# A third PSUM bank for the hidden layer of an MLP stage, taken from two banks that gate logits and prefix sums held

## The chip, the cores and the metric

The kernel runs on one core of one Trainium2 chip. The metric is the device time of one execution in microseconds (us), from the first instruction to the last and what lies around them. The engines are PE (TensorE), DVE (VectorE), ACT (ScalarE), POOL (GpSimd) and SP (SyncE, which only issues transfers here).

## What is computed

The reference is one transformer block over 16 sequences of 512 tokens with 256 features, float32 in and out:

```python
x = x + ga * attn_block(h)           # windowed attention, a linear scan, and an MLP inside
    # its last lines: h = layernorm(x); x = x + gelu(h @ W1 + b1) @ W2 + b2      (256 -> 1024 -> 256)
h = layernorm(x) * (1 + cb) + sb
x = x + gb * moe(h)                  # gate = h @ gate_w, top 2 of 8 experts, softmax of the two, SwiGLU experts
```

The kernel does it in three phases: the mixer (attention and scan, up to 790 us of the profiled execution), the MLP together with the gate and the sorting of tokens into the queues of their experts (790 to 1236 us), and the experts (from 1236 us on). The change lies in the middle phase alone.

## The kernel before

**The phase `mlp` (L1169)** works through 16 blocks `b` of 512 tokens, one sequence each. The first four bodies and the last are written out, the others are a loop. Every float32 product is split in a high and a low float16 part, and a product is three matmuls (`hi_lo_products`, L132). Every engine has its own program in a fixed order, tied to the others by counting semaphores; nothing is planned at run time.

PE, block b (`body`, L1378):

- `hidden(b, c)` (L1325) for c = 0 to 7: six matmuls of 128x512 each into a bank of `pj`, the first layer's chunk c. After c = 0 comes `prefix(b-3)` (L1365), the running counts of tokens per expert, into bank `pp`.
- `transpose_x(b+1)` (L1315): eight transposes of the next block's normalised rows, four into each bank of `pj`.
- `transpose_rows(b-2)` (L1345): sixteen transposes into `pt`.
- `project(b, t)` (L1335) for t = 0 to 3: the second layer, 25 matmuls of 128x256 each into `po`. The first of them waits chunk by chunk for the low parts (`low_done`), chunks 0 to 3 from POOL and 4 to 7 from DVE. After t = 1 comes `gate(b-2)` (L1356), 24 small matmuls, into bank `pg`.

ACT, block b (L1430): a tanh of block b-3 (`weigh`), then for every c the Gelu of `pj` into `hid` (L1441, four buffers) and, one chunk behind, its high part (L1445); at c = 1 and c = 2 it issues two stores (`store_rows`, and `store_x2` of block b-1, which waits for POOL's `x2`). Then `x_parts(b+1)` (L1408) takes the transposes out of `pj`, `copy_rows` takes `pt`, and two pieces of expert weights are converted.

DVE, block b (L1578): `place(b-3)` (L1537; it reads the prefix sums at L1548 and L1550, steps 14 and 15 of its counter `route`), `moments_x2(b-1)`, `deviations`, the low parts of chunks 4 to 7 (L1592), `scale_x2`, `low_x(b+1)`, then `add_x1(b, t)` (L1576), which takes `po`, for t = 0 to 3 with `shift_x2`, `split_rows` (L1505) and `choose(b-2)` (L1513; its first step reads the gate logits) between them, and the low parts of the expert weights (L1610).

POOL, block b (L1646): the low parts of chunks 0 to 3 (L1649), eight indirect sends of block b-3's entries (L1804), then `residual(b)` (L1637): for each t two operations (L1642, L1644) behind `add_x1(b, t)`.

PSUM has eight banks. Before the change they are two of `pj` (used in turn by c, and one for each half of the transposes), two of `po`, two of `pt`, one `pg` and one `pp`. Three waits order them for PE: `hidden(b, c)` from c = 2 on waits for the Gelu of chunk c-2, `transpose_x(b)` waits for all eight Gelus of the block before, and `gate(a)` waits until `choose(a-1)` has read the logits.

Of the kernel before, what the change touches and what calls it, by code (L numbers as in the profile page):

```python
# [20 lines left out]
ACT = mybir.ActivationFunctionType  # L21
# [7 lines left out]
P = 128  # L29
# [102 lines left out]
def hi_lo_products(pe, out, lhs, rhs, start, stop):  # L132

    pe.matmul(out, lhs[0], rhs[0], start=start, stop=False)  # L134
    pe.matmul(out, lhs[0], rhs[1], start=False, stop=False)  # L135
    return pe.matmul(out, lhs[1], rhs[0], start=False, stop=stop)  # L136
# [1028 lines left out]
HB = 4  # L1165
# [3 lines left out]
def mlp(nc, din, w, x_w, scratch, out, NB, keep, capacity, ahead):  # L1169
# [4 lines left out]
    with ExitStack() as ctx:  # L1174
        m = Memory(nc, ctx, "mlp_")
# [9 lines left out]
        hid = m.sb("hid", [P, HB, L])  # L1185
# [19 lines left out]
        picked = m.sb("picked", [P, TT * 2, E])  # L1205
        slotf = m.sb("slotf", [P, TT * 2])
        iota8 = m.sb("iota8", [P, E])
        pj = m.ps("pj", [P, 2, 512])
        po = m.ps("po", [P, 2, 512])
        pt = m.ps("pt", [P, 2, 1024], F16)  # L1210
        pg = m.ps("pg", [P, 512])
        pp = m.ps("pp", [P, 512])
        base = keep["base"]

        n1_in, n1_out, x1_out = keep["n1_in"], keep["n1_out"], keep["x1_out"]
# [9 lines left out]
        hid_mm, hid_f = m.counter("hid_mm", FMC), m.counter("hid_f", FMC)  # L1225
# [16 lines left out]
        route = m.counter("route", ROUTE)  # L1242
# [5 lines left out]
        def loop(eng, body):  # L1248

            for b in range(4):  # L1250
                body(b, min(b, 3), False)
            with eng.Fori(4, NB - 1) as b:
                body(b, 3, False)
            body(NB - 1, 3, True)


        def low_done(eng, b, c):

            if c < 0:
                b, c = b - 1, c + FMC  # L1260
            on_pool = len([q for q in POOLED if q <= c])
            sig, n = (hid_lo_pool, on_pool) if c in POOLED else (hid_lo, c + 1 - on_pool)
            eng.wait_ge(sig.sem, sig.at(b, n))

        def half(ap, t):
            return ap[:, t % 2, 0:D]

        def rows_of(ap, b):
            return ap[bass.ds(b, 1), :, :].rearrange("a (t p) d -> p (a t) d", p=P)

# [42 lines left out]
        @block.tensor  # L1313
        def _(pe):
            def transpose_x(b):  # L1315
                for k in range(KD):
                    if k == 0:
                        pe.wait_ge(n1_in.sem, n1_in.at(b + 1, 0))
                        pe.wait_ge(hid_f.sem, hid_f.at(b, 0))
                    for t in range(TT):  # L1320
                        last = pe.transpose(pj[:, k, t * P:(t + 1) * P], nrm[:, t, k * P:(k + 1) * P],
                                            w["identf"][:])
                    last.then_inc(xT_mm.sem, 1)

            def hidden(b, c):  # L1325
                if c == 0:
                    pe.wait_ge(xT_lo.sem, xT_lo.at(b, 2))
                if c >= 2:
                    pe.wait_ge(hid_f.sem, hid_f.at(b, c - 1))
                for k in range(KD):  # L1330
                    last = hi_lo_products(pe, pj[:, c % 2, :], [a[:, k, c * P:(c + 1) * P] for a in w["w1"]],
                                          [a[:, k, :] for a in xT], k == 0, k == KD - 1)
                last.then_inc(hid_mm.sem, 1)

            def project(b, t):  # L1335
                pe.wait_ge(out_sb.sem, out_sb.at(b, t - 1))
                for c in range(FMC):
                    if t == 0:
                        low_done(pe, b, c)
                    hi_lo_products(pe, half(po, t), [a[:, c, t * P:(t + 1) * P] for a in hd],  # L1340
                                   [a[:, c, :] for a in w["w2"]], c == 0, False)
                pe.matmul(half(po, t), w["ones"][:], w["b23"][:], start=False, stop=True
                          ).then_inc(out_mm.sem, 1)

            def transpose_rows(a):  # L1345
                pe.wait_ge(row_lo.sem, row_lo.at(a, 1))
                for u in range(2):
                    for t in (2 * u, 2 * u + 1):
                        for i in range(2):
                            for k in range(KD):  # L1350
                                at = ((t % 2) * 4 + i * 2 + k) * P
                                last = pe.transpose(pt[:, u, at:at + P], rows[:, t, i, k * P:(k + 1) * P],
                                                    w["identh"][:])
                    last.then_inc(hT_mm.sem, 1)

            def gate(a):  # L1356
                pe.wait_ge(hT_sb.sem, hT_sb.at(a, 2))
                pe.wait_ge(route.sem, route.at(a - 1, 1))
                for t in range(TT):
                    for k in range(KD):  # L1360
                        last = hi_lo_products(pe, pg[:, t * E:(t + 1) * E], [hT[:, t, i * 2 + k, :] for i in range(2)],
                                              [g[:, k, :] for g in w["gate"]], k == 0, k == KD - 1)
                last.then_inc(gate_mm.sem, 1)

            def prefix(a):  # L1365

                pe.wait_ge(route.sem, route.at(a, 12))
                flat = mem[:].rearrange("p t e -> p (t e)")
                pe.matmul(pp[:, 0:TT * E], w["before"][:], flat, start=True, stop=False)
                for t in range(1, TT):  # L1370
                    pe.matmul(pp[:, t * E:TT * E], w["ones"][:], flat[:, 0:(TT - t) * E], start=False,
                              stop=(t == TT - 1))
                for t in range(TT):
                    last = pe.matmul(pp[:, TT * E:TT * E + E], w["ones"][:], mem[:, t, :], start=(t == 0),
                                     stop=(t == TT - 1))
                last.then_inc(prefix_mm.sem, 1)

            def body(b, behind, last):  # L1378
                for c in range(FMC):
                    hidden(b, c)  # L1380
                    if behind >= 3 and c == 0:
                        prefix(b - 3)
                if not last:
                    transpose_x(b + 1)
                if behind >= 2:
                    transpose_rows(b - 2)
                for t in range(TT):
                    project(b, t)
                    if behind >= 2 and t == 1:
                        gate(b - 2)  # L1390

            transpose_x(0)
            loop(pe, body)
            prefix(NB - 3)
            for a in (NB - 2, NB - 1):
                transpose_rows(a)
                gate(a)
                prefix(a)

        @block.scalar  # L1400
        def _(act):
# [15 lines left out]
            def weigh(a):  # L1417
                act.wait_ge(route.sem, route.at(a, 13))
                act.activation(gap[:], gap[:], ACT.Tanh, scale=0.5).then_inc(gapped.sem, 1)

            def store_rows(a):
                act.wait_ge(row_lo.sem, row_lo.at(a, 1))
                act.dma_start(token_rows(scratch["xs"], a, 0, D), rows[:].bitcast(F32).rearrange(
                    "p t i d -> p t (i d)")).then_inc(row_out.sem, 16)
# [5 lines left out]
            def body(b, behind, last):  # L1430
                if behind >= 3:
                    weigh(b - 3)
                for c in range(FMC + 1):
                    if behind >= 2 and c == 1:
                        store_rows(b - 2)
                    if behind >= 1 and c == 2:
                        store_x2(b - 1)
                    if c < FMC:
                        act.wait_ge(hid_mm.sem, hid_mm.at(b, c + 1))
                        low_done(act, b, c - HB)  # L1440
                        act.activation(hid[:, c % HB, :], pj[:, c % 2, :], ACT.Gelu, bias=w["mb1"][:, c:c + 1]  # L1441
                                       ).then_inc(hid_f.sem, 1)
                    if c > 0:
                        act.wait_ge(hid_f.sem, hid_f.at(b, c))
                        act.copy(hd[0][:, c - 1, :], hid[:, (c - 1) % HB, :]).then_inc(hid_hi.sem, 1)  # L1445
                if not last:
                    x_parts(b + 1)
                if behind >= 2:
                    copy_rows(b - 2)
                act.wait_ge(piece_in.sem, piece_in.at(b, 32))  # L1450
                for _, area, places in piece(b):
                    act.copy(places[0], area).then_inc(piece_hi.sem, 1)
# [753 lines left out]
```

## Time and profile before

| | us |
|---|---|
| median of 3 runs | 1850.15 |
| lowest, highest of these | 1847.6, 1857.65 |
| the profiled execution's own time | 1838.65 |
| its span, first to last instruction | 1836.9 |
| PE busy in the span | 1668.2 (91%) |
| DVE, POOL, ACT busy | 1370.2, 1046.1, 936.7 |
| granted TensorE clock, mean | 0.975 |

The profiled execution is 11.5 us below the median of the runs. Busy time is summed over three phases with different limits; the rows further down are of the MLP phase. In a row of the timeline, the first number is the start in us from the span's start, the second the time from there to the end of the last instruction merged into the row; x4 means four instructions; the brackets give how long the engine stood idle before it and what ended that.

### The profile page before, as it was taken

The numbers are of one execution on the slowest core, as the hardware profiler recorded it, in microseconds if no ns is written. First come the engines' busy times: TensorE is split into PE (matmuls) and PEld (weight loads), VectorE is DVE, ScalarE is ACT, GpSimd is POOL, SyncE is SP. The second block draws the span as 40 slices with busy tenths as digits, with TensorE's granted clock in tenths as the row PEclk, the third lists the DMA queues.
The fourth block names the chain that finished last, engine by engine and source line by source line (L and its number), as shares of the span: only waits on it lengthen the run. The fifth ranks groups of instructions, "written<-read, shape, count | busy, mean of one in ns | idle before, by whom it ended". The sixth has DMA issues, their size and how long they took to land. (4 is left out here: it accounts for less than half of the span.)

```text
span 1836.9 us, 64266 instructions
## 1 busy us (share of the span) xinstructions
PE 1668.2 (91%) x22568; PEld 1283.6 (70%) x22569; DVE 1370.2 (75%) x3187; ACT 936.7 (51%) x1756; POOL 1046.1 (57%) x1332
## 2 busy tenths in 40 slices
PE   5899999999999999889999999938999999999997
PEld 2666666666666666656666666636888888888886
DVE  7788888878888778658898889874666666666665
ACT  3355555555555555445665556614555555555553
POOL 5443333333333333345888888866766666666664
PEclk8899999999999999999999999969999999999998
DMA  5333333333333332335545445534876666766774
GB/s 163 94 97 97 97 97 97 97 97 97 97 97 97 97 97 80 91 113 175 154 149 166 127 139 150 153 87 84 137 131 130 130 127 127 134 125 129 135 128 68
DMA packets 248427, 215.57 MB, mean 117 GB/s; under 512 B 116148, under 2 KB 225143, under 8 KB 248112
## 3 DMA queue, kind: packets, MB, share of 16 engines
q1 hardware_dynamic: 194480, 138.35, 29.5%
q0 software_dynamic: 35904, 55.99, 16.2%
q10 hardware_dynamic: 17856, 18.37, 3.0%
q8 instruction: 161, 2.64, 0.6%
q14 instruction: 26, 0.21, 0.1%
HBM read 108.61 MB, written 62.12 MB: 93 GB/s over the span
## 5 line engine op out<-in xcount | busy, mean ns | idle before, releaser
L2064 POOL DMA_INDIRECT out<-experts_y,lead_entry x142 | 231.3, 1629 | 153.6 <-DVE experts_y L2042 126.5
L1985 ACT ACTIVATE experts_g<-experts_pg,x_b 128x256 f32<-128x256 f32 x284 | 119.0, 470 | 217.9 <-PE experts_pv L136 213.9
L888 ACT ACTIVATE mixer_prob<-mixer_sc 128x1024 f32<-128x1024 f32 x128 | 130.9, 1023 | 178.1 <-PE mixer_sc L723 178.1
L2007 DVE TENSOR_SCALAR experts_v<-experts_v 128x512 f32<-128x512 f32 x142 | 64.0, 451 | 174.4 <-ACT experts_v L1985 174.4
L1014 DVE TENSOR_REDUCE w_mx<-mixer_sc 128x8 bf16<-128x1024 f32 x128 | 156.0, 1219 | 37.6 <-PE mixer_sc L695 36.9
L1795 POOL DMA_INDIRECT lead_rows<-scratch_xs,lead_entry x142 | 153.3, 1080 | 50.1 <-issue 42.4
L1804 POOL DMA_INDIRECT scratch_queue<-lead_sends,lead_slot x128 | 152.9, 1195 | 43.6 <-issue 32.8
L134 PE MATMUL experts_pg<-lead_xT,x_w 128*128 128x256 f16 x568 | 156.6, 276 | 19.2 <-issue 9.4
L134 PE MATMUL experts_py<-x_w,experts_hh 128*128 x568 | 155.7, 274 | 2.0 <-DVE experts_hl L2019 2.0
L1143 POOL TENSOR_TENSOR mixer_oTl<-mixer_on,mixer_oTh 128x128 f16<-128x128 f32 x128 | 54.2, 433 | 181.3 <-ACT mixer_oTh L898 181.0
L135 PE MATMUL experts_pg<-lead_xT,x_w 128*128 128x256 f16 x568 | 156.2, 275 | 0.0
L136 PE MATMUL experts_pg<-lead_xT,x_w 128*128 128x256 f16 x568 | 156.1, 275 | 0.0
L134 PE MATMUL experts_pv<-lead_xT,x_w 128*128 128x256 f16 x568 | 155.7, 274 | 0.0
L135 PE MATMUL experts_pv<-lead_xT,x_w 128*128 128x256 f16 x568 | 155.7, 274 | 0.0
L136 PE MATMUL experts_pv<-lead_xT,x_w 128*128 128x256 f16 x568 | 155.7, 274 | 0.0
L136 PE MATMUL experts_py<-x_w,experts_hl 128*128 x568 | 155.6, 274 | 0.0
L135 PE MATMUL experts_py<-x_w,experts_hh 128*128 x568 | 155.6, 274 | 0.0
L134 PE MATMUL mlp_po<-w_w_hi,lead_rows 128*128 128x256 f16 x512 | 139.5, 273 | 0.3 <-DVE lead_rows L1592 0.2
L136 PE MATMUL mlp_po<-w_w_hi,lead_rows 128*128 128x256 f16 x512 | 139.5, 273 | 0.0
L135 PE MATMUL mlp_po<-w_w_lo,lead_rows 128*128 128x256 f16 x512 | 139.5, 272 | 0.0
L723 PE MATMUL mixer_sc<-mixer_Qh,w_Kz 64*128 64x128 f16 x2048 | 131.3, 217 | 2.1 <-issue 2.1
L1985 ACT ACTIVATE experts_v<-experts_pv,x_b 128x256 f32<-128x256 f32 x284 | 119.1, 479 | 0.0
(380 smaller groups left out, 5357.1 us busy)
## 6 DMA issues: line engine op xcount, KB each, us to landing
w_V<-w_V SPq DMA_DIRECT2D x48, 256.0 KB, 4.5
w_Kz<-mixer_Kt SPq DMA_DIRECT2D x128, 64.0 KB, 2.4
mixer_hres<-mixer_h SPq DMA_DIRECT2D x16, 512.0 KB, 3.2
scratch_xs<-scratch_mod SPq DMA_DIRECT2D x64, 128.0 KB, 4.6
scratch_x<-w_x SPq DMA_DIRECT2D x16, 512.0 KB, 2.8
scratch_n<-w_x SPq DMA_DIRECT2D x32, 256.0 KB, 2.1
w_nrm<-scratch_n SPq DMA_DIRECT2D x16, 512.0 KB, 4.8
mlp_stage<-in_x_w SPq DMA_DIRECT2D x16, 512.0 KB, 4.1
```

Of the source, the lines that this page charges most:

```text
L134: pe.matmul(out, lhs[0], rhs[0], start=start, stop=False)
L135: pe.matmul(out, lhs[0], rhs[1], start=False, stop=False)
L136: return pe.matmul(out, lhs[1], rhs[0], start=False, stop=stop)
L723: last = pe.matmul(sc[:, 2 + h, at:at + P], Kz[half_rows(h), j, i, c, keys], queries(q, h, c, n), start=False, stop=(c + j == 2 and i == 1))
L888: act.activation(prob[:, n % 2, :].rearrange("p (c j) -> p c j", c=2), sc[:, 2:4, :], ACT.Exp, scale=SCALE).then_inc(exped.sem, 1)
L1014: dve.tensor_reduce(mx[:, s % 2, :].rearrange("p (h r) -> p h r", h=2)[:, :, 0:4], sc[:, 0:2, :].rearrange("p h (j k) -> p h j k", j=4), A ...
L1143: pool.tensor_tensor(oTl[:, :, tok], on[:, n % 4, :, :], oTh[:, :, tok], ALU.subtract).then_inc(oT_lo.sem, 1)
L1795: pool.indirect_dma_start(out=self.rows[:, s, t, :], out_offset=None, in_=self.scratch["xs"][0:n_rows, :] if n_rows else self.scratch["xs" ...
L1804: pool.indirect_dma_start(out=self.scratch["queue"], out_offset=bass.IndirectOffsetOnAxis(ap=self.slot[:, q, 2 * t + k:2 * t + k + 1], axi ...
L1985: act.activation(dst[:, q, f * ROWS:(f + 1) * ROWS], bank[:, q, f * ROWS:(f + 1) * ROWS], fn, bias=x["b1"][:, bass.ds(e, 1), bias + 2 * q ...
L2007: dve.tensor_scalar(v[:, q, :], v[:, q, :], -8.0, 10.0, ALU.max, ALU.min).then_inc(v_cut.sem, 1)
L2064: pool.indirect_dma_start(out=out, out_offset=bass.IndirectOffsetOnAxis(ap=entry[:, s, t, 0:1].bitcast(I32), axis=0), in_=y[:, s % 2, t, : ...
```

## The change

`pj` gets three banks; `hidden(b, c)` uses bank (c + 1) mod 3 and waits, from c = 3 on, for the Gelu of chunk c-3. `transpose_x(b)` still uses banks 0 and 1; its first half now waits for the Gelu of chunk 5 of the block before, its second half for that of chunk 6. The gate logits and the prefix sums become the two halves of one bank `pr`, and `gate(a)` waits until `place(a-1)` has read the prefix sums (step 15 of `route`) instead of until `choose(a-1)` has read the logits (step 1). No operation on data is added or taken away.

```diff
-        pj = m.ps("pj", [P, 2, 512])
+        pj = m.ps("pj", [P, 3, 512])
...
-        pg = m.ps("pg", [P, 512])
-        pp = m.ps("pp", [P, 512])
+        pr = m.ps("pr", [P, 2, 256])
+        pg, pp = pr[:, 0, :], pr[:, 1, :]
...
+        def hidden_bank(c):
+            return pj[:, (c + 1) % 3, :]
...
             def transpose_x(b):
                     if k == 0:
                         pe.wait_ge(n1_in.sem, n1_in.at(b + 1, 0))
-                        pe.wait_ge(hid_f.sem, hid_f.at(b, 0))
+                    if not (isinstance(b, int) and b == 0):
+                        pe.wait_ge(hid_f.sem, hid_f.at(b, k - 2))
...
             def hidden(b, c):
-                if c >= 2:
-                    pe.wait_ge(hid_f.sem, hid_f.at(b, c - 1))
+                if c >= 3:
+                    pe.wait_ge(hid_f.sem, hid_f.at(b, c - 2))
                 for k in range(KD):
-                    last = hi_lo_products(pe, pj[:, c % 2, :], ...
+                    last = hi_lo_products(pe, hidden_bank(c), ...
...
             def gate(a):
-                pe.wait_ge(route.sem, route.at(a - 1, 1))
+                pe.wait_ge(route.sem, route.at(a - 1, 15))
...
-                        act.activation(hid[:, c % HB, :], pj[:, c % 2, :], ACT.Gelu, ...
+                        act.activation(hid[:, c % HB, :], hidden_bank(c), ACT.Gelu, ...
```

## Rows read from the trace of the kernel before

**Rows 1.** The page: busy us (share of the span) xinstructions of each engine.

```profile
PE 1668.2 (91%) x22568; PEld 1283.6 (70%) x22569; DVE 1370.2 (75%) x3187; ACT 936.7 (51%) x1756; POOL 1046.1 (57%) x1332
```

**Rows 2.** Waits, 885 to 1205 us: waiter <- releaser: us, times, longest.

```profile
DVE mlp_xb L1576 <- PE mlp_po L1342: 13.9, 15, 1.1
...
POOL mlp_xb L1642 <- DVE mlp_xb L1576: 9.9, 13, 1.1
PE mlp_pj L134 <- ACT mlp_hid L1441: 9.6, 12, 1.0
```

**Rows 3.** Waits of PE alone, 800 to 1190 us; columns as above.

```profile
PE mlp_pj L1321 <- ACT mlp_hid L1441: 12.9, 15, 0.9
```

**Rows 4.** Timeline of PE, 1001 to 1009 us (block 8).

```profile
1001.16 0.38 PE L136 MATMUL mlp_pj<-lead_xT,w_w_lo 128*128 128x512 f16 x1
...
1002.50 0.39 PE L134 MATMUL mlp_pj<-lead_xT,w_w_hi 128*128 128x512 f16 x1 [0.96 <-ACT mlp_hid L1441]
...
1007.26 0.38 PE L135 MATMUL mlp_pj<-lead_xT,w_w_hi 128*128 128x512 f16 x1
1007.48 0.38 PE L136 MATMUL mlp_pj<-lead_xT,w_w_lo 128*128 128x512 f16 x1
1008.71 1.09 PE L1321 MATMUL mlp_pj<-w_identf,w_nrm 128*128 128x128 f32 x8 [0.86 <-ACT mlp_hid L1441]
```

**Rows 5.** Timeline of ACT, the same block: Gelus of chunks 2, 3 and 7.

```profile
1001.76 0.69 ACT L1441 ACTIVATE mlp_hid<-mlp_pj,w_mb 128x512 f32<-128x512 f32 x1 [1.50 <-PE mlp_pj L136]
...
1002.86 0.69 ACT L1441 ACTIVATE mlp_hid<-mlp_pj,w_mb 128x512 f32<-128x512 f32 x1
...
1007.97 0.69 ACT L1441 ACTIVATE mlp_hid<-mlp_pj,w_mb 128x512 f32<-128x512 f32 x1
```

**Rows 6.** Timeline of DVE, block 2 (first row) and blocks 7 to 9.

```profile
865.07 0.42 DVE L1576 TENSOR_TENSOR mlp_xb<-mlp_po,mlp_xb 128x256 f32<-128x256 f32 x1 [0.44 <-PE mlp_po L1342]
...
993.47 0.42 DVE L1576 TENSOR_TENSOR mlp_xb<-mlp_po,mlp_xb 128x256 f32<-128x256 f32 x1 [1.05 <-PE mlp_po L1342]
...
1008.89 2.55 DVE L1592 TENSOR_TENSOR lead_rows<-mlp_hid,lead_rows 128x512 f16<-128x512 f32 x4
...
1017.25 1.23 DVE L1511 TENSOR_TENSOR mlp_rows<-mlp_h,mlp_rows 128x1024 f16<-128x1024 f32 x1
1019.53 0.42 DVE L1576 TENSOR_TENSOR mlp_xb<-mlp_po,mlp_xb 128x256 f32<-128x256 f32 x1 [1.05 <-PE mlp_po L1342]
...
1045.30 0.42 DVE L1576 TENSOR_TENSOR mlp_xb<-mlp_po,mlp_xb 128x256 f32<-128x256 f32 x1 [1.05 <-PE mlp_po L1342]
```

**Rows 7.** Tile of the gate logits, block 8: ns min/median/max, first and last start us.

```profile
L136 PE MATMUL mlp_pg<-w_gate_hi,mlp_hT x8: 166/166/167, 1016.0 to 1016.6; 128*128 128x8 f16 x8
```

**Rows 8.** Timeline of POOL, blocks 6 to 8: residual t = 3, and seventh sends.

```profile
972.15 1.64 POOL L1642 TENSOR_TENSOR mlp_xb<-mlp_xb,mlp_ga 128x256 f32<-128x256 f32 x1 [1.15 <-DVE mlp_xb L1576]
...
989.30 1.97 POOL L1804 DMA_INDIRECT scratch_queue<-lead_sends,lead_slot  x1 [0.31 <-issue]
...
998.22 1.64 POOL L1642 TENSOR_TENSOR mlp_xb<-mlp_xb,mlp_ga 128x256 f32<-128x256 f32 x1 [0.44 <-DVE mlp_xb L1576]
...
1015.36 1.21 POOL L1804 DMA_INDIRECT scratch_queue<-lead_sends,lead_slot  x1 [0.30 <-issue]
...
1023.98 1.64 POOL L1642 TENSOR_TENSOR mlp_xb<-mlp_xb,mlp_ga 128x256 f32<-128x256 f32 x1 [1.15 <-DVE mlp_xb L1576]
```

**Rows 9.** Timeline of PE, end of the phase: the first matmul of gate(14).

```profile
1206.43 0.18 PE L134 MATMUL mlp_pg<-w_gate_hi,mlp_hT 128*128 128x8 f16 x1 [1.90 <-ACT mlp_hT L1405]
```

**Rows 10.** Timeline of DVE there: second read of prefix(13), first read of gate(14).

```profile
1207.33 0.16 DVE L1550 TENSOR_TENSOR w_base<-w_base,mlp_pp 128x8 f32<-128x8 f32 x1
...
1213.08 0.17 DVE L1524 COPY mlp_lg<-mlp_pg 128x32 f32<-128x32 f32 x1
```

**Rows 11.** Windows: us, busy of PE, PEld, DVE, ACT, POOL (instructions), clock, DMA, GB/s.

```profile
905.10:1164.50 259.40, 242.60 (x2042) 168.58 (x2042) 229.37 (x691) 153.11 (x251) 215.37 (x201) 1.00 0.51 147
1199.60:1236.00 36.40, 8.20 (x130) 6.89 (x127) 27.43 (x135) 4.47 (x7) 22.16 (x23) 0.61 0.42 104
```

More of the change, by code:

```diff
@@ L1327, in hidden @@
                     pe.wait_ge(xT_lo.sem, xT_lo.at(b, 2))
-                if c >= 2:
-                    pe.wait_ge(hid_f.sem, hid_f.at(b, c - 1))
+                if c >= 3:
+                    pe.wait_ge(hid_f.sem, hid_f.at(b, c - 2))
                 for k in range(KD):
-                    last = hi_lo_products(pe, pj[:, c % 2, :], [a[:, k, c * P:(c + 1) * P] for a in w["w1"]],
+                    last = hi_lo_products(pe, hidden_bank(c), [a[:, k, c * P:(c + 1) * P] for a in w["w1"]],
                                           [a[:, k, :] for a in xT], k == 0, k == KD - 1)
@@ L1440, in body @@
                         low_done(act, b, c - HB)
-                        act.activation(hid[:, c % HB, :], pj[:, c % 2, :], ACT.Gelu, bias=w["mb1"][:, c:c + 1]
+                        act.activation(hid[:, c % HB, :], hidden_bank(c), ACT.Gelu, bias=w["mb1"][:, c:c + 1]
                                        ).then_inc(hid_f.sem, 1)
```

## Prediction, before the change was run

> **What bounds the kernel now.** I read the page first, then the waits of the MLP phase, then the timeline of one block on each engine. PE is busy for 91% of the span [rows 1], an average over three phases, so it says little about a change in one of them. In the waits of the middle phase, in block 4 and later PE stops twice a block for a Gelu: twelve times in `hidden` (9.6 us in all, [rows 2]) and, with the first blocks, fifteen times before `transpose_x` (12.9 us, [rows 3]). The timeline of one block shows where: chunk 4 of the hidden layer starts 1.34 us after the last matmul of chunk 3, and the transposes start 1.23 us after the last matmul of chunk 7 [rows 4]. Matmuls that wait for nothing follow each other at 0.22 us [rows 4], so these places lose 1.12 and 1.01 us; that is about 0.16 more for each than the idle time in the brackets, which counts from a modelled end. Chunk 4 waits since the Gelu of chunk 2 comes late (it starts at 1001.76 [rows 5], behind two stores on ACT's queue), the transposes since the Gelu of chunk 7 has to end, 1007.97 + 0.69 = 1008.66 [rows 5].
>
> But a block is a ring of four engines. DVE takes PE's product at t = 2 and waits for it in each of the blocks 3 to 15, 13.9 us together, 1.05 us in a block [rows 2, 6]; for the rest of the block it waits next to nothing. POOL waits for DVE at its t = 3 once a block, 9.9 us together [rows 2], in some blocks 1.15 us and in others 0.44 us [rows 8]. What PE wins beyond these waits is lost again in DVE or POOL.
>
> **What the change removes.** Work: nothing. Waits of PE: both kinds above. With three banks chunk 4 needs the Gelu of chunk 1. I run block 8 again with the ACT pace of its own rows: Gelus that have their input follow each other at 1002.86 - 1001.76 = 1.10 us [rows 5], and six matmuls take 1.29 us. Chunk 4 starts at 1001.38 rather than 1002.50. Chunk 5 starts at 1002.67 and needs the Gelu of chunk 2, ready at 1001.76 + 0.69 = 1002.45. Chunk 6 starts at 1003.96 and needs that of chunk 3, ready at 1003.55. Chunk 7 ends at 1006.55. The Gelus of chunks 5 and 6 end at about 1005.75 and 1006.85; the halves of the transposes ask for them at 1006.55 and, 0.47 us on, at 1007.02. So nothing stops PE here, though the last margin is only 0.2 us. PE's own gain: 15 x 1.02 = 15.3 us at the transposes and 9.6 + 12 x 0.16 = 11.5 us in `hidden`, 26.8 us together.
>
> **What of it reaches the end.** Blocks 0 and 1 have no gate and no sends, and PE sets their pace: 2 x 1.01 us come through. In block 2 DVE has 0.44 us of waiting left at t = 2 [rows 6]: 0.4. That makes 2.5 us. For blocks 3 to 15 I take PE's wins as more than enough (2.1 us a block) and ask for the other engines.
>
> DVE first. Between 1019.53 and 1045.30 it has 25.77 us, between 993.47 and 1019.53 26.06 us [rows 6]; without the wait of 1.05 its own work takes 24.72 and 25.01 us. After its last low part (1008.89 + 2.55 = 1011.44) it reaches the end of `split_rows` at 1017.25 + 1.23 = 1018.48 [rows 6], 7.04 us later. PE, from that low part, has the last four matmuls of `project(0)` (0.44), `project(1)`, the gate and `project(2)`. A `project` is 25 matmuls at half the width, 25 x 0.11 = 2.7 us, the gate's 24 matmuls take 0.6 [rows 7]: 6.5 us and some 0.3 of handing over. So DVE, not PE, is late at t = 2, by about 0.2 us. DVE alone would let 13.9 us through, 16.4 with the first blocks.
>
> POOL next. It goes from one t = 3 to the next in 25.76 us with a wait of 1.15, and in 26.07 us with a wait of 0.44 [rows 8]: its own ring (low parts, eight sends, residual, and the way back through ACT's Gelu) takes 24.6 us in a short block and 25.6 us in a long one. The long one has slower sends, 1.97 us against 1.21 for the seventh [rows 8]. If POOL can't be late, only its waits come through: 9.9 + 2.5 = 12.4 us. It can be late a little: its result goes to a store and to DVE's statistics, and at the end of the phase one block's lag, some 0.6 us, stays hidden. **Sum: 12.4 + 0.6 = 13 us.** The bounds of this term are 8.1 (all blocks long) and 16.4 (POOL never late); I stay near POOL's row as both rings must fit in the same block.
>
> **The other edits.** `gate(a)` now waits for `place(a-1)`. Queued behind it on PE are the gate's own matmuls and `project` t = 2 and 3. Within the loop it costs nothing, by the order alone: gate comes after `project(b, 0)`, that needs the low parts of chunk 7, and DVE makes these after `place` has read the prefix sums. Only at the end of the phase can it bite: gate(14) starts at 1206.43 [rows 9], the reads end at 1207.33 + 0.16 [rows 10], so it is 1.1 us later; but its reader comes at 1213.08 [rows 10], and these 5.6 us cover it. Were the cover gone, it would cost 1.1 us once. The second wait of `transpose_x` adds one instruction to PE's queue in 15 blocks. The trace doesn't show its like; between nothing and the 0.22 us of a matmul, 0 to 3.3 us. I take nothing, for the sequencer meets it while the first half's transposes run. The prefix sums will be the next late thing on PE: PE reaches them sooner and has to wait for `choose`. That is at most the 1.05 us by which PE gets ahead, and PE has that to spare.
>
> Durations are from the profiled execution, 1838.65 us for a span of 1836.9 (the table above); with 13 us less it would take 1825.6. The median of the runs stands 11.5 us higher; the same step from 1850.15 gives 1837.
>
> **Rivals.**
> - *All blocks are long.* DVE and POOL disturb each other: the same POOL operation takes 1.64 us at t = 3 under DVE's weight work [rows 8], and the seventh send has its two lengths. In the new ring `choose` and the residual lie fully on each other. Then each block wins 0.44: 13 x 0.44 + 2.5 = 8.2 us, 1842. Chance 0.15. The Trainium skill, "SBUF — State Buffer", section "Who interferes with whom", has it that DVE and GpSimd share one pair of ports, locked for a whole instruction; by that rule overlap costs a whole instruction, and the sum would be nearer this rival's. The two lengths of the send agree with it.
> - *POOL falls behind* (slower). If POOL lags DVE by more than one send with its gap (1.21 + 0.30 = 1.5 us [rows 8]), further sends fall under DVE's long operations and take 0.76 more each (1.97 - 1.21). One such send makes the ring 25.63 + 0.76 = 26.39 us against 25.92 now, 13 x 0.47 - 2.5 = 3.6 us slower (1854); two make it 27.15, 13.5 us slower (1864). It decides itself where POOL no longer waits at t = 3. Against it: a long block's POOL is late by 0.6 us only, and the next short one takes that back. Chance 0.08.
> - *POOL is never late* and DVE alone bounds: 16.4 us, 1834. Chance 0.10, inside my range.
> - *PE sets the pace*, DVE's small operations shrinking out of POOL's way: 26.8 us, 1823. Against it: DVE's own work of 24.7 us and more. Chance 0.04.
> - *The change does nothing that shows*: the wait moves whole to the prefix sums or to the first `project`, 1850. For it: three rings within 1 us of each other; against it: DVE stands idle for 1.05 us in every block. Chance 0.09.
> - *The clock.* It was 1.00 in the loop, the 2.4 GHz level, despite these stops, and 0.61 where PE worked 8.2 of 36.4 us [rows 11]. PE gets fewer stops, so I see no fall. The Trainium skill, "TensorE: Matmul & The Clock Gate", section "A second HAM failure mode: psum-queue depth-cycling", warns that cycling through banks can make the clock oscillate, by short stops between groups; the rows show such stops without it. Were it so for a whole hidden layer, its 10.3 us would double, 165 us in all. Chance 0.02.
>
> **How the numbers follow.** My forecast has the remaining 0.52. A change of 0.5%, 9.3 us, is about what a measurement of this kernel can tell. Faster by more: nearly all of the forecast (0.46), DVE's and PE's cases (0.14) and a part of the long blocks (0.04), 0.64. Slower by more: 0.02 for the clock and 0.07 for POOL falling behind with two or more sends. The rest, 0.27, is within. The range goes from 1830 (POOL never late, and some 4 us of the spread of the runs, 1847.6 to 1857.65) to 1852 (nothing shows, with some spread).
>
> **What would show it.** Right: the two waits for a Gelu leave PE's list or shrink below 0.2 us; DVE's wait at t = 2 falls from 1.05 us to near nothing; POOL's at t = 3 too; a block takes 24.7 to 25.2 us; PE waits instead for `choose` before the prefix sums and for low parts in `project(b, 0)`. The phase from 885 to 1205 us is 10 us shorter and the experts' is as long as before. Wrong: DVE still waits 1 us a block for PE (then the third bank didn't free PE); a Gelu wait at chunk 5 or at the second half of the transposes; sends that grew (POOL falling behind); a granted clock below 1.00 in the loop.

## The result, and the profile after

The changed kernel takes 1839.52 us (median of 20 runs, 1832.6 to 1845.77), the kernel before on the same chips 1847.52 us (20 runs). The ratio is 0.9959, 95% interval 0.9944 to 0.9974: 7.6 us less, between 4.8 and 10.3. The forecast was 13 us less, 1837 us from a median of 1850.15.

| us | before | after |
|---|---|---|
| span of the profiled execution | 1836.9 | 1836.0 |
| first transposes to first matmul of the experts | 445.44 | 438.15 |
| of it: first matmul of `hidden` (4.08 us behind the first transposes in both) to POOL's t = 3 of block 3 | 99.73 | 97.45 |
| from there to POOL's t = 3 of block 15 | 309.97 | 304.72 |
| from there to the experts | 31.66 | 31.90 |
| experts | 600.84 | 600.73 |
| mean length of blocks 4 to 14 (transposes to transposes) | 25.94 | 25.44 |

The spans differ by 0.9 us only since the mixer, which nothing touches, took 6.5 us longer in this execution (the MLP phase starts at 797.12 instead of 790.62). The phase itself is 7.3 us shorter, which agrees with the 7.6 us from the ratio of the runs. All line numbers behind the edit stand 4 higher than before.

From the waits of the kernel after, 885 to 1205 us (waiter, releaser, us in all, times, longest), against [rows 2, 3]:

```profile
PE mlp_pj L134 <- ACT mlp_hid L1445: 3.2, 2, 1.6
POOL mlp_xb L1646 <- DVE mlp_xb L1580: 2.5, 5, 0.8
PE mlp_po L134 <- DVE lead_rows L1596: 2.1, 9, 0.9
PE mlp_pr L1373 <- DVE mlp_mem L1537: 1.7, 2, 0.9
DVE mlp_xb L1580 <- PE mlp_po L1346: 1.1, 1, 1.1
```

PE's wait before the transposes is gone from the list. That of `hidden` is down from 12 times to 2, DVE's for PE from 13.9 us to 1.1, POOL's for DVE from 9.9 to 2.5. The waits the bank was meant to remove are removed. What the list can't show is an engine that is slower while it works. So I went on to POOL's timeline of one block, beside DVE's.

POOL, kernel after, sends of block 7 and low parts of block 8:

```profile
985.26 1.18 POOL L1808 DMA_INDIRECT scratch_queue<-lead_sends,lead_slot  x1 [0.30 <-issue]
986.74 1.50 POOL L1808 DMA_INDIRECT scratch_queue<-lead_sends,lead_slot  x1 [0.30 <-issue]
988.54 2.48 POOL L1808 DMA_INDIRECT scratch_queue<-lead_sends,lead_slot  x1 [0.30 <-issue]
991.33 1.84 POOL L1808 DMA_INDIRECT scratch_queue<-lead_sends,lead_slot  x1 [0.30 <-issue]
993.47 1.67 POOL L1808 DMA_INDIRECT scratch_queue<-lead_sends,lead_slot  x1 [0.31 <-issue]
995.44 0.96 POOL L1808 DMA_INDIRECT scratch_queue<-lead_sends,lead_slot  x1 [0.30 <-issue]
...
1005.75 3.39 POOL L1653 TENSOR_TENSOR lead_rows<-mlp_hid,lead_rows 128x512 f16<-128x512 f32 x3 [0.91 <-ACT lead_rows L1449]
```

DVE, kernel after, at the same times:

```profile
985.52 1.89 DVE L1596 TENSOR_TENSOR lead_rows<-mlp_hid,lead_rows 128x512 f16<-128x512 f32 x3
987.32 1.67 DVE L1500 SCALAR_TENSOR_TENSOR mlp_h<-mlp_x,mlp_mv,mlp_shsc 128x256 f32<-128x256 f32 x4
988.91 1.28 DVE L1573 TENSOR_TENSOR lead_xT<-lead_rows,lead_xT 128x512 f16<-128x512 f32 x2
990.11 0.42 DVE L1580 TENSOR_TENSOR mlp_xb<-mlp_po,mlp_xb 128x256 f32<-128x256 f32 x1
...
992.36 0.68 DVE L1513 CAST mlp_rows<-mlp_h 128x1024 f16<-128x1024 f32 x1
993.08 1.23 DVE L1515 TENSOR_TENSOR mlp_rows<-mlp_h,mlp_rows 128x1024 f16<-128x1024 f32 x1
...
1008.09 1.08 DVE L119 TENSOR_SCALAR mlp_rs<-mlp_ve 128x4 int32<-128x4 int32 x1
```

The same send takes 0.96 us or 2.48. Three of the stretched ones end at one distance behind an operation of DVE: 986.74 + 1.50 = 988.24 is 0.83 behind the end of the low parts (985.52 + 1.89), 991.02 is 0.83 behind the end of `low_x` (988.91 + 1.28), 995.14 is 0.83 behind the end of `split_rows` (993.08 + 1.23). The 1.84 ends behind another operation at another distance: 993.17 is 0.13 behind the end of DVE's cast (992.36 + 0.68), the first half of `split_rows`. Of the 49 sends over 1.1 us from 885 to 1205 us, 40 end 0.83 to 0.84 us behind a DVE operation whose inputs both lie in SBUF and the other nine 0.12 us behind a cast, all eight of 1.83 or 1.84 us among them. The forecast's long seventh send of 1.97 us [rows 8] was of this kind too; the cast beside it in the kernel before:

```profile
990.48 0.68 DVE L1509 CAST mlp_rows<-mlp_h 128x1024 f16<-128x1024 f32 x1
```

It ends at 991.16, the send at 989.30 + 1.97 = 991.27. And it goes both ways: DVE's L119, an operation on 128x4 numbers, takes 1.08 us and ends at 1009.17, 0.03 behind POOL's low parts (1005.75 + 3.39). POOL's eight sends of a block add up to 9.1, 10.4 or 11.6 us after, in blocks 4 to 14, against 9.3 or 10.5 before; the 11.6, with the send of 2.48, is new, and its two blocks are 26.6 us long where the others are 24.8 to 25.4.

Groups of the kernel after and then of the kernel before, 905 to 1164.5 us (count | busy us, mean ns):

```profile
L1808 POOL DMA_INDIRECT scratch_queue<-lead_sends,lead_slot x83 | 105.5, 1271 | 23.6 <-issue 20.6 <-DVE mlp_h L1500 2.4
...
L119 DVE TENSOR_SCALAR mlp_rs<-mlp_ve 128x4 int32<-128x4 int32 x11 | 11.9, 1081 | 0.4
...
L1537 DVE TENSOR_TENSOR mlp_mem<-mlp_oh 128x32 bf16<-128x32 f32 x10 | 5.8, 583 | 1.5
```

```profile
L1804 POOL DMA_INDIRECT scratch_queue<-lead_sends,lead_slot x81 | 99.8, 1233 | 23.2 <-issue 19.8 <-DVE mlp_h L1496 3.0
...
L119 DVE TENSOR_SCALAR mlp_rs<-mlp_ve 128x4 int32<-128x4 int32 x10 | 9.7, 974 | 0.3
...
L1533 DVE TENSOR_TENSOR mlp_mem<-mlp_oh 128x32 bf16<-128x32 f32 x10 | 3.5, 346 | 1.5
```

The end of the phase and the loop's clock, kernel after, against [rows 9, 10, 11] (PE, DVE, window):

```profile
1206.60 0.17 PE L134 MATMUL mlp_pr<-w_gate_hi,mlp_hT 128*128 128x8 f16 x1 [3.09 <-DVE w_base L1554]
...
1206.29 0.16 DVE L1554 TENSOR_TENSOR w_base<-w_base,mlp_pr 128x8 f32<-128x8 f32 x1
...
1212.04 0.17 DVE L1528 COPY mlp_lg<-mlp_pr 128x32 f32<-128x32 f32 x1
...
905.10:1164.50 259.40, 251.79 (x2085) 169.75 (x2084) 239.93 (x708) 153.76 (x259) 221.88 (x205) 1.00 0.53 154
```

gate(14) now waits 3.09 us for the prefix sums to be read, and its reader still comes 5.4 us later. The granted clock of the loop is 1.00 (the 2.4 GHz level), as before.

### The profile page after: what moved, and what is told of

It reads as the page before. It is cut to its first block and busy times, and to the rows that moved or that the text cites. A ratio compares the mean times of both kernels' runs of the same rounds, so it can differ in the third digit from the quotient of the medians.

```text
span 1836.0 us, 64265 instructions
## 1 busy us (share of the span) xinstructions
PE 1680.5 (92%) x22568; PEld 1286.5 (70%) x22569; DVE 1380.2 (75%) x3187; ACT 931.9 (51%) x1756; POOL 1046.1 (57%) x1332
## 5 line engine op out<-in xcount | busy, mean ns | idle before, releaser
L1799 POOL DMA_INDIRECT lead_rows<-scratch_xs,lead_entry x142 | 152.0, 1070 | 49.5 <-issue 42.4
```

Of the source, the lines that this page charges most:

```text
L1799: pool.indirect_dma_start(out=self.rows[:, s, t, :], out_offset=None, in_=self.scratch["xs"][0:n_rows, :] if n_rows else self.scratch["xs" ...
```

## The experiments

Theory A runs through all of them: POOL's ring (low parts, sends, residual, and back through ACT) sets the pace of the changed kernel's blocks, so that PE's win comes through as far as POOL has slack. The other letters stand for rivals. Ratios are to the kernel before on the same chip; "block" is the mean length of blocks 4 to 14 and "phase" the MLP phase, both of the one profiled execution; "send" is the mean of one send in 905 to 1164.5 us.

| run | median us | ratio, 95% interval | phase us | block us | send ns |
|---|---|---|---|---|---|
| kernel before | 1847.52 | 1 | 445.44 | 25.94 | 1233 |
| the change | 1839.52 | 0.9959 (0.9944 to 0.9974) | 438.15 | 25.44 | 1271 |
| e1_hidden_only | 1848.71 | 0.9998 (0.9979 to 1.0017) | 442.98 | 25.58 | 1227 |
| e2_transposes_only | 1847.15 | 0.9975 (0.9957 to 0.9994) | 445.66 | 26.18 | 1325 |
| e3_light_pool | 1824.56 | 0.9872 (0.9845 to 0.9898) | 424.46 | 24.59 | 1245 |
| e4_light_dve | 1837.30 | 0.9922 (0.9894 to 0.9951) | 433.85 | 25.07 | 1252 |
| e5_before_light_pool | 1833.58 | 0.9916 (0.9896 to 0.9935) | 431.41 | 24.93 | 1229 |
| e6_shared_bank_only | 1853.11 | 1.0006 (0.9984 to 1.0028) | 447.65 | 26.15 | 1298 |
| e7_cast_on_act | 1842.02 | 0.9950 (0.9935 to 0.9966) | 442.49 | 25.88 | 1229 |
| e8_cast_on_act_three_pooled | 1823.43 | 0.9857 (0.9835 to 0.9880) | 424.83 | 24.41 | 1086 |
| e9_three_pooled | 1835.09 | 0.9890 (0.9864 to 0.9916) | 430.64 | 24.77 | 1095 |
| e10_two_banks_rebalanced | 1852.57 | 1.0006 (0.9986 to 1.0026) | 451.50 | 26.25 | 1038 |
| e11_before_three_pooled | 1850.55 | 0.9982 (0.9962 to 1.0002) | 443.89 | 25.66 | 1070 |
| e12_light_split | 1841.83 | 0.9922 (0.9882 to 0.9961) | 435.52 | 25.18 | 1232 |

**Each wait of PE alone.** From the changed kernel, the transposes wait for all Gelus again:

```diff
-                    if not (isinstance(b, int) and b == 0):
-                        pe.wait_ge(hid_f.sem, hid_f.at(b, k - 2))
+                    if k == 0 and not (isinstance(b, int) and b == 0):
+                        pe.wait_ge(hid_f.sem, hid_f.at(b, 0))
```

> Theory A (POOL's ring, stretched by DVE, bounds a block once PE no longer waits): PE is offered about 1 us in each of the blocks 4 to 15 and POOL takes only some 0.45 us of it a block, so this half alone brings nearly the whole of the gain of these blocks: 4 to 6 us less than the kernel before, against 7.6 for the whole change; block 5 to 14 near 25.5 us. Theory B (PE still sets the pace, the halves add up): 11.5 of the 26.8 us offered, so 3.3 us less, blocks near 25.7 us.

Or `hidden` waits for the chunk before last again:

```diff
-                if c >= 3:
-                    pe.wait_ge(hid_f.sem, hid_f.at(b, c - 2))
+                if c >= 2:
+                    pe.wait_ge(hid_f.sem, hid_f.at(b, c - 1))
```

> Theory A (POOL's ring bounds): about 1 us is offered to PE in each block, POOL takes 0.45 of it, and the first three blocks give their 2.3 us as well: 6 to 8 us less than the kernel before, as much as the whole change. Theory B (PE sets the pace, the halves add up): 15.3 of 26.8 us offered, so 4.3 us less.

Both missed theory A's times, 4 to 6 and 6 to 8 us: they brought 0 and 4.6, though the block of the first, 25.58, is near the 25.5 of theory A. The second came to theory B's 4.3. B falls only with the lighter POOL below, for which it gave no gain. From the waits of the first run, then of the second, 885 to 1205 us:

```profile
PE mlp_pj L1325 <- ACT mlp_hid L1445: 13.0, 11, 1.4
DVE mlp_xb L1580 <- PE mlp_po L1346: 8.1, 13, 1.0
POOL mlp_xb L1646 <- DVE mlp_xb L1580: 7.6, 12, 1.1
```

```profile
PE mlp_pj L134 <- ACT mlp_hid L1445: 17.2, 12, 2.0
DVE mlp_xb L1580 <- PE mlp_po L1346: 2.7, 7, 1.0
POOL mlp_xb L1646 <- DVE mlp_xb L1580: 2.3, 2, 1.1
```

Removing one of PE's waits lengthens the other (17.2 us against 9.6 in `hidden` before; 13.0 against 9.4 before the transposes in the same stretch). In the second run POOL has hardly a wait left, its sends grow to 1325 ns, and two blocks take over 28 us: the rival by which POOL falls behind, though not as a net loss of time. The parts are 0 and 4.6 us against 7.6 together; with some 3.5 us of uncertainty on each, the runs don't show whether they add up.

**A lighter POOL, a lighter DVE.** From the changed kernel, and in e5 from the kernel before, POOL's multiplication by `ga` is left out; in e4 DVE takes one Newton step instead of three:

```diff
-                    pool.tensor_tensor(xb[:, t, :], xb[:, t, :], ga[:, 0, :], ALU.mult).then_inc(x2_gated.sem, 1)
-                    pool.wait_ge(x2_gated.sem, x2_gated.at(b, t + 1))
```

```diff
-ROOT = 13
+ROOT = 7
...
-    for _ in range(3):
+    for _ in range(1):
```

> The changed kernel without POOL's multiplication by ga in the residual: it leaves out that factor, so x2 is xb + x, and POOL has four operations of 0.72 to 1.7 us less in each block. Theory A (POOL's ring bounds): the blocks shorten from 25.5 us to DVE's own 24.5 to 24.9, 8 to 12 us below the changed kernel, 15 to 20 us below the kernel before. Theory C (DVE's own work bounds already): within 2 us of the changed kernel. Theory B (PE sets the pace): within 2 us too.

> The changed kernel with one Newton step in place of three in the MLP phase's inverse root: it leaves out six small operations of DVE, 1.2 us in each block. Theory A (POOL's ring bounds): DVE gets idle time and the time stays within 3 us of the changed kernel. Theory C (DVE's own work bounds): 1.2 us in 13 blocks, 12 to 16 us below the changed kernel.

> The kernel before the change without POOL's multiplication by ga (x2 is xb + x, the factor is left out). Theory A (ring of POOL and DVE): POOL's result at t = 3 comes about 1 us sooner, so the Gelu of chunk 2 too, and PE's wait before chunk 4 goes; its wait before the transposes stays. Blocks 24.7 to 25.1 us instead of 25.9, 10 to 14 us below the kernel before; the third bank is then worth the remaining 8 to 12 us, more than the 7.6 it brought with the heavy POOL. If POOL's lighter work alone made the 23.7 us of the changed kernel without the multiplication, the time here is 20 us or more below the kernel before.

The lighter POOL took 0.85 us off a block and 16 us off the changed kernel (ratio 0.9872 against 0.9959), more than the 8 to 12 of theory A. POOL waits for DVE again, and DVE hardly for PE. From the waits of e3 and then of e5, 885 to 1205 us:

```profile
POOL mlp_x L1646 <- DVE mlp_xb L1580: 21.3, 13, 2.2
DVE mlp_xb L1580 <- PE mlp_po L1346: 1.6, 2, 1.0
```

```profile
DVE mlp_xb L1576 <- PE mlp_po L1342: 15.7, 23, 1.1
PE mlp_pj L1321 <- ACT mlp_hid L1441: 10.3, 12, 0.9
```

The lighter DVE, 1.2 us of work less, took 0.37 off a block and, by the ratios, 7 us off the changed kernel: neither theory A's 3 nor theory C's 12 to 16. So POOL's side bounds the changed kernel, as theory A has it, though not wholly: DVE's work counts for a third of its size. In e5 the kernel before, made light, keeps PE's wait before the transposes, but the one in `hidden` is gone from its list: that wait came from POOL's `x2`, behind which ACT's Gelu of chunk 2 stands. Between e5 and e3 the third bank is worth 8 us (0.9916 to 0.9872, some 6 us either way; 7 us in the phase). That is no more than with the heavy POOL, so a lighter POOL alone wasn't shown to make the bank worth more: DVE's wait fell by 14.1 us from e5 to e3, and the block by only 0.34.

**The shared bank and the gate's wait alone**, from the kernel before:

```diff
-        pg = m.ps("pg", [P, 512])
-        pp = m.ps("pp", [P, 512])
+        pr = m.ps("pr", [P, 2, 256])
+        pg, pp = pr[:, 0, :], pr[:, 1, :]
...
-                pe.wait_ge(route.sem, route.at(a - 1, 1))
+                pe.wait_ge(route.sem, route.at(a - 1, 15))
```

> The kernel before the change, with gate logits and prefix sums in one bank and the gate's wait for the prefix sums to be read, but two banks of pj. All theories: no cost, within 3 us of the kernel before, blocks at 25.9 us; gate(14) starts about 1 to 3 us later and its reader is not delayed. If the shared bank cost something, it is 3 us or more slower.

1.0006: no cost that can be measured. The blocks of its profiled execution are 0.2 us longer than those of the kernel before, with nothing to show for it in the ratio; a difference of that size between two blocks of the table says little.

**The stretch of the sends.** From the changed kernel, the cast of the rows' high half goes from DVE to ACT (`choose` and the add of t = 2 go ahead of `split_rows`); e8 does that and keeps only three of the four low parts on POOL:

```diff
+                act.copy(rows[:, :, 0, :], h2[:]).then_inc(row_hi.sem, 1)
...
-                dve.tensor_copy(rows[:, :, 0, :], h2[:]).then_inc(row_hi.sem, 1)
```

```diff
-POOLED = (0, 1, 2, 3)
+POOLED = (0, 1, 2)
```

> The changed kernel with the high half of the gate's rows made by ACT, which is idle there, in place of DVE's cast of 0.68 us; DVE chooses first and makes the low half after t = 2. If DVE's cast is what stretches POOL's last sends (theory A, the lock of DVE on POOL), the eight sends of a block take 9.1 to 9.4 us in all blocks instead of 9.1 to 11.6 and a block takes 24.5 to 24.9: 7 to 11 us below the changed kernel. If other operations of DVE stretch them, the sends keep 10.4 us and more in most blocks, and the time is within 4 us of the changed kernel.

> As the run before, and the low part of chunk 3 goes from POOL (1.15 us) to DVE (0.64 us). Theory A: POOL's ring loses 1.2 us, DVE's own work is what it was before (24.7 us): blocks 24.5 to 24.9 us even if some sends stay long, 8 to 12 us below the changed kernel. Theory C (DVE bounds): no gain over the run before, or 0.6 us a block more.

The cast alone brought nothing that shows: the sends of 1.83 us are gone from e7, but most blocks still had sends of 10.3 to 10.7 us, and the 2.48 came up again, in more blocks than in the changed kernel. With three low parts on POOL as well nearly every block has the same pattern, sends of 8.7 us in all, and the kernel is the fastest of the study, 26 us under the kernel before and 19 under the changed one, where theory A had 8 to 12. To see which of the two moves did it, e9 makes only the second:

> The changed kernel with three instead of four low parts of a block on POOL, the fourth on DVE; the cast of the high half stays on DVE. It tells which of the two moves made the version with both so fast. Theory A (POOL's ring of 25.4 us bounds the changed kernel): POOL's ring loses a low part of about 1.15 us and falls to 24.3; DVE gets 0.64 us more on its own 24.7 to 25.0, so DVE bounds at 25.3 to 25.6, POOL waits for DVE again at t = 3, and the time is within 4 us of the changed kernel. Theory D (DVE's longer list shortens by itself when POOL is light, since its operations are no longer stretched by POOL's): blocks of 24.6 to 25.0, 5 to 10 us below the changed kernel.

POOL of e9, block 8:

```profile
1016.14 1.15 POOL L1653 TENSOR_TENSOR lead_rows<-mlp_hid,lead_rows 128x512 f16<-128x512 f32 x1
1018.23 2.28 POOL L1653 TENSOR_TENSOR lead_rows<-mlp_hid,lead_rows 128x512 f16<-128x512 f32 x2 [0.94 <-ACT lead_rows L1449]
...
1027.47 0.96 POOL L1808 DMA_INDIRECT scratch_queue<-lead_sends,lead_slot  x1 [0.31 <-issue]
1028.74 1.23 POOL L1808 DMA_INDIRECT scratch_queue<-lead_sends,lead_slot  x1 [0.30 <-issue]
1030.27 1.22 POOL L1808 DMA_INDIRECT scratch_queue<-lead_sends,lead_slot  x1 [0.31 <-issue]
...
1038.18 1.64 POOL L1646 TENSOR_TENSOR mlp_xb<-mlp_xb,mlp_ga 128x256 f32<-128x256 f32 x1 [0.77 <-DVE mlp_xb L1580]
```

and two operations of DVE in e9, the first the subtraction of `split_rows` in block 8, the second as a group of ten blocks:

```profile
1032.22 1.63 DVE L1515 TENSOR_TENSOR mlp_rows<-mlp_h,mlp_rows 128x1024 f16<-128x1024 f32 x1
...
L119 DVE TENSOR_SCALAR mlp_rs<-mlp_ve 128x4 int32<-128x4 int32 x10 | 1.7, 170 | 0.3
```

Theory D holds and theory A's bound from DVE falls. DVE has a low part of 0.64 more, yet the block is 24.77, and the time is 13 us below the changed kernel by the ratios and 7.5 by the phase (theory D had 5 to 10). POOL's low parts end (1020.51) before DVE comes to L119, which takes 0.17 us again instead of 1.08; and the sends are over (1031.49) before the subtraction of `split_rows` starts (1032.22). One low part less changes when the two engines meet.

The bank in that setting, twice. e10 is e8 with the banks and waits of the kernel before (the first lines of it, against e8, are below), e11 the kernel before with `POOLED = (0, 1, 2)`:

```diff
-        pj = m.ps("pj", [P, 3, 512])
+        pj = m.ps("pj", [P, 2, 512])
...
```

> The version with the cast on ACT and three low parts on POOL, but with the banks and the waits of the kernel before (two for the hidden layer, one each for gate logits and prefix sums). It measures what the third bank is worth where POOL has slack. Theory A (what PE wins is passed on as far as the next engine has slack): PE's two waits come back at 1.0 us each, blocks of 25.0 to 25.4 us, 10 to 16 us above the version with three banks. Theory E (the lighter POOL and DVE alone made that version fast and the bank is worth there what it was worth in the change itself or less): 0 to 8 us above it.

> The kernel before, its banks and waits untouched, with three instead of four low parts on POOL. Against the three-bank version with three low parts on POOL it measures the third bank alone where POOL has slack, without the cast on ACT that blurred the last such pair. Theory A (what PE wins comes through as far as POOL and DVE have slack): DVE takes 0.64 us more, still waits for PE a little, and blocks are 25.6 to 26.0, the kernel 12 to 18 us above the version with three banks, so the bank is worth more here than the 0.4% of the change. Theory E (the bank is worth what it was worth in the change, the rest is the lighter POOL): 5 to 9 us above it, blocks of 25.0 to 25.4.

e10 lost 28 us to e8 (1.0006 against 0.9857), more than either theory gave. It isn't a clean measure of the bank: ACT's cast waits for DVE's rows (16.9 us, 12 times), the Gelus queued behind it are late, and with two banks PE waits for them:

```profile
PE mlp_pj L1324 <- ACT mlp_hid L1450: 22.2, 12, 2.3
...
ACT mlp_rows L1428 <- DVE mlp_h L1514: 16.9, 12, 2.9
```

e11 is the clean pair to e9. Its block is 25.66, as theory A had it, with PE's wait before the transposes back (not that in `hidden`):

```profile
POOL mlp_xb L1642 <- DVE mlp_xb L1576: 19.1, 13, 1.5
PE mlp_pj L1321 <- ACT mlp_hid L1441: 17.9, 12, 1.5
DVE mlp_xb L1576 <- PE mlp_po L1342: 12.9, 36, 0.6
```

From e11 to e9 the ratio falls from 0.9982 to 0.9890, 17 us (the two intervals together leave some 6 us either way; the phase is 13.3 us shorter). The same bank that brings 7.6 us where POOL holds four low parts brings 13 to 17 where it holds three.

**Is it the low half of `split_rows`?** From the changed kernel that subtraction is cut to 8 columns, and its half of the rows is set to zero once ahead of the loop:

```diff
-                dve.tensor_tensor(rows[:, :, 1, :], h2[:], rows[:, :, 0, :], ALU.subtract).then_inc(row_lo.sem, 1)
+                dve.tensor_tensor(rows[:, 0, 1, 0:8], h2[:, 0, 0:8], rows[:, 0, 0, 0:8], ALU.subtract).then_inc(row_lo.sem, 1)
```

> The changed kernel with the low half of the rows (the 1.23 us subtraction of split_rows on DVE) left out but for 8 columns; that half of the rows is zero. It relieves DVE by the same 1.2 us as the run with one Newton step, but of an operation that lies beside POOL's sends. Theory F (the sends beside that operation are stretched by it, so POOL's ring is long because of it): sends of a long block fall from 10.4 us by 0.7 to 1.5, blocks of 24.2 to 24.7, 12 to 20 us below the changed kernel. Theory A without F (POOL's ring has its length whatever DVE runs beside it): blocks of 25.0 to 25.4 as with one Newton step, 0 to 6 us below the changed kernel.

Theory F holds for the sends and falls for the block. POOL of e12, block 5:

```profile
940.63 1.50 POOL L1809 DMA_INDIRECT scratch_queue<-lead_sends,lead_slot  x1 [0.31 <-issue]
942.44 2.48 POOL L1809 DMA_INDIRECT scratch_queue<-lead_sends,lead_slot  x1 [0.30 <-issue]
945.22 1.83 POOL L1809 DMA_INDIRECT scratch_queue<-lead_sends,lead_slot  x1 [0.30 <-issue]
947.36 0.96 POOL L1809 DMA_INDIRECT scratch_queue<-lead_sends,lead_slot  x1 [0.31 <-issue]
```

The seventh send is back at 0.96 now that the subtraction is out of its way, and the sums of 10.4 and 11.6 us are now mostly 9.7 and 10.9. But the 1.50 and the 2.48 ahead of it stay, behind the low parts and `low_x`, and the 1.83, behind the cast. The block is 25.18, not 24.2 to 24.7, and close to the 25.07 of the run that relieved DVE by as much elsewhere. Neither of the two operations tried, the cast and this subtraction, makes POOL's ring long by itself; e9 points to the order in which the two lists meet.

## Why the prediction was right in its direction and too large in its size

**The bound, and PE's side: right.** The two waits are gone but for two stops of 1.60 us in `hidden` (3.2 us), both at chunk 5, where the prediction had put a sign of being wrong. There the Gelu of chunk 2 stands behind `store_x2`, which waits 3.43 us for POOL's `x2`, so they are POOL's lateness and not the bank's. ACT, block 8 of the kernel after:

```profile
1004.48 0.69 ACT L1445 ACTIVATE mlp_hid<-mlp_pj,w_mb 128x512 f32<-128x512 f32 x1 [3.43 <-POOL mlp_x L1648]
```

The last margin of 0.2 us, at the second half of the transposes, held in every block.

**The first blocks: right.** 2.5 us forecast, 99.73 - 97.45 = 2.3 measured.

**DVE: its wait right, its own work not.** Its wait at t = 2 fell from 13.9 us to 1.1, but blocks 3 to 15 shortened by 5.25 only. So DVE's own list, which the prediction took over at 24.72 and 25.01 us, grew by 13.9 - 1.1 - 5.25 = 7.55 us, 0.6 in each of 12 blocks; in the loop window it is busy for 239.93 us instead of 229.37 [rows 11]. Part of it is the sum in `choose`, which lies beside POOL's residual and takes 583 ns on average instead of 346.

**POOL's term was mis-sized.** This is the step that failed: "its own ring takes 24.6 us in a short block and 25.6 us in a long one", hence 9.9 + 0.6 = 10.5 us in blocks 3 to 15. They brought 309.97 - 304.72 = 5.25. The missing 5.25 is made of three parts. 2.5 us of POOL's waits stayed. The 0.6 of lag at the end didn't come (the tail is 0.24 longer). The rest, 10.5 - 2.5 - 0.6 - 5.25 = 2.15 us, is growth of POOL's own ring, 0.18 in each of 12 blocks; its sends grew by 38 ns each, 0.3 us a block. For POOL as for DVE, I took the lengths seen before as the lengths of the list. POOL's two were two of several meetings with DVE's list, and with its slack gone POOL meets it in a third way, with sends of 11.6 us.

**The rivals.** "All blocks are long" gave 8.2 us and a block of 25.5; measured were 7.6 and 25.44. (The forecast's lower bound of 8.1 is the same sum.) Its size was the best of all, in part by luck, for not every block is long: 24.8, 25.4 and 26.6 alternate. "POOL falls behind" happened in two blocks, as one send over its length each, and didn't decide the sum; in e2 it was stronger. Its price per block, 26.39 us with one more long send, was near (26.6). "PE sets the pace" and "nothing shows" fell, and so did the clock: 1.00 in the loop throughout. In the forecast the Trainium skill, "SBUF — State Buffer", "Who interferes with whom", stood for the rival that came nearest. Its sentence that the one who issues first holds the shared pair "for the whole instruction; the other fully blocks" agrees with L119 ending 0.03 us behind POOL's low parts. The page also reports a probe in which tensor_tensor didn't stall DMA issued by GpSimd, and marks its reason as inferred. Here indirect sends, which take their targets from a tile in SBUF, ended 0.83 us behind three different tensor_tensors, and for these the measurement decides.

**The other edits: right.** The shared bank and the gate's wait cost nothing (1.0006), and gate(14) waits behind a cover of 5.4 us. PE does wait for `choose` before the prefix sums, but twice, 1.7 us, and for low parts in `project(b, 0)` nine times, 2.1 us. The second wait of `transpose_x` was not tried by itself.

**What to look for.** A block of 24.7 to 25.2 us was forecast and 25.44 came; the phase was to lose 10 us from 885 to 1205 and lost 5.25 in blocks 3 to 15, 7.3 in all. Of the signs of being wrong, two came: sends that grew, and the wait at chunk 5.

What stays open: in the kernel after, a send takes 1.22 us in some blocks, ending 0.83 behind an operation of `shift_x2`, and 1.84 in others, ending 0.12 behind the cast, with the same operations of DVE at the same distances. And `store_x2`, through which POOL's lateness reaches ACT's Gelus and PE, was never moved to another place in ACT's queue.

## What to carry to other kernels

When a change frees an engine, the gain is passed on as far as the next engines have slack, and that slack is not their idle time alone: two engines that block each other work at lengths that depend on when their lists meet. So look at the spread of one instruction's duration from block to block (here 0.96 to 2.48 us for the same send, 0.17 to 1.18 for the same 128x4 operation) before taking a ring's length as fixed. And move a little work between the two engines along with the freed resource: three low parts on POOL instead of four made the same bank worth 13 to 17 us instead of 7.6 (leaving out the multiplication on POOL did not: 8 us), and with the cast on ACT as well the kernel came to 0.9857 of the kernel before.

## What the runs showed of the hardware that was not expected

A send issued by POOL takes 0.96 us alone. Beside DVE's large tensor_tensors (low parts, `low_x`, the subtraction of `split_rows`) or a scalar_tensor_tensor of `shift_x2`, all with both inputs in SBUF, every send over 1.1 us ended 0.83 to 0.84 us behind the end of that operation; beside DVE's cast of 0.68 us, sends of 1.83 to 1.98 us ended 0.12 behind it. In the kernels whose cast is on ACT (e7, e8, e10) there is no such send from 885 to 1205 us. In the other direction a DVE operation on 128x4 numbers takes 1.08 to 1.18 us when it falls behind a low part of POOL (1.15 us) and 0.17 when it doesn't. The residual of POOL and `split_rows` of DVE lengthen each other too: L1515 took 1.23 us beside a send and 1.63 beside the residual, whose first two operations then took 1.25 and 1.59 us instead of 0.74 and 0.72 (e9).
